# Bias sum and head maxima of the second attention, one VectorE operation per head

### What is the reference?

```python
def _L1_xattn_ref(query, key, value, key_padding_mask, Wq, ..., logit_scale, bias_table):
    q = proj(query, Wq, bq)                       # (32, 16, 128, 8)
    k = proj(key, Wk, bk)                         # (32, 16, 77, 8)
    v = proj(value, Wv, bv)
    scale = base_scale * jnp.minimum(jnp.exp(logit_scale), 4.0)
    scores = jnp.einsum('bhqd,bhkd->bhqk', q, k) * scale[None, :, None, None]
    scores = scores + _rel_bias(bias_table, tq, tk)[None]
    scores = jnp.where(key_padding_mask[:, None, None, :], neg, scores)
    attn = jax.nn.softmax(scores, axis=-1)
    out = jnp.einsum('bhqk,bhkd->bhqd', attn, v)
    ...
x = x + jnp.tanh(g_xattn[1]) * _L1_xattn_ref(_layernorm(x), ctx, ctx, mask, ...)
x = x + jnp.tanh(g_ffn[1]) * _L1_ffn_ref(_layernorm(x), ...)
```

### What was edited?

The two stages `bias(h)` and `maxima(h)` become one. It loops over the eight heads of the half; each operation adds scores (from PSUM) and bias and accumulates the maximum. For the first half sum and maximum are negated (scale -1, minimum), and ScalarE's exponential takes its input with scale -1. The semaphores `mx` and `lo` go; `sb` is signalled by the last of the eight operations. The stage stands where `bias(h)` stood in VectorE's list.

```diff
@@ -1308,7 +1308,7 @@
     bSS = m["banks"][:, 0:2, 0:HG * SK]
     NHF = 2
     HH = NH // NHF
-    s = sems("d", "set x2 x2b own mv2 inv nb2 xn2 xT xTs q qs kb vp sc sb mx su lo ex pT pTs pv os oT "
+    s = sems("d", "set x2 x2b own mv2 inv nb2 xn2 xT xTs q qs kb vp sc sb su ex pT pTs pv os oT "
                   "ao aT aTs y x3 mv3 nb3 xn3 zT zTs sg oh f mc pk tr res")
     st_o = [sem(f"d_out{u}") for u in two]
     l_y = [sem(f"d_y{u}") for u in two]
@@ -1455,9 +1455,10 @@
 
         def exps(h):
             def stage(b, u):
-                act.wait_ge(s["lo"], 1 * b + h + 1)
+                act.wait_ge(s["sb"], NHF * b + h + 1)
                 for head in range(h * HH, (h + 1) * HH):
-                    last = nc.scalar.activation(SC[u][:, head, :], SC[u][:, head, :], ACT.Exp, bias=top[u][:, head:head + 1])
+                    last = nc.scalar.activation(SC[u][:, head, :], SC[u][:, head, :], ACT.Exp, bias=top[u][:, head:head + 1],
+                                                scale=-1.0)
                 last.then_inc(s["ex"], 1)
             return stage
 
@@ -1553,18 +1554,14 @@
                 dve.wait_ge(s["sc"], N * b + 2 * h + 2)
                 if h == 0:
                     wait(dve, s["pT"], N * (b - 1))
-                k = slice(h * HH, (h + 1) * HH)
-                half = lambda t: t.rearrange("p (c h) k -> p c h k", c=2)
-                nc.vector.tensor_tensor(half(SC[u][:, k, :]), bSS.rearrange("p c (h k) -> p c h k", h=HG),
-                                        half(biasQ[:, k, :]), ALU.add).then_inc(s["sb"], 1)
-            return stage
-
-        def maxima(h):
-            def stage(b, u):
-                dve.wait_ge(s["sb"], NHF * b + h + 1)
-                k = slice(h * HH, (h + 1) * HH)
                 wait(dve, s["su" if h else "ex"], b - 1)
-                nc.vector.tensor_reduce(top[u][:, k], SC[u][:, k, :], AX.X, ALU.max, negate=(h == 0)).then_inc(s["mx" if h else "lo"], 1)
+                for head in range(h * HH, (h + 1) * HH):
+                    first = head % HG * SK
+                    last = nc.vector.tensor_tensor_reduce(
+                        out=SC[u][:, head, :], in0=bS[head // HG % 2][:, first:first + SK], in1=biasQ[:, head, :],
+                        scale=1.0 if h else -1.0, scalar=NEG if h else -NEG, op0=ALU.add, op1=ALU.max if h else ALU.min,
+                        accum_out=top[u][:, head:head + 1])
+                last.then_inc(s["sb"], 1)
             return stage
 
         def mix(b, u):
@@ -1619,8 +1616,8 @@
         pipeline(dve, B, [
             (shared(3), 1), (shared(11), 4), (shared(9), 3), (stats2, 0), (mix, 3), (shared(4), 1), (shared(0), 0),
             (shared(10), 3), (shared(1), 0), (shared(7), 2), (shared(6), 2), (pick, 5), (narrow, 5), (bias(0), 1),
-            (maxima(0), 1), (residual, 3), (shared(2), 0), (shared(8), 2), (shared(5), 1), (stats3, 3), (bias(1), 1),
-            (choose, 4), (maxima(1), 1)])
+            (residual, 3), (shared(2), 0), (shared(8), 2), (shared(5), 1), (stats3, 3), (bias(1), 1),
+            (choose, 4)])
 
     def pool_program(pool):
         pool.wait_ge(s["set"], 1)
@@ -1681,7 +1678,7 @@
         inv3 = inv_std((mv3, v3e, nm3, r3, nb3, "mv3", "nb3", "xn3"))
 
         def subtract(b, u):
-            pool.wait_ge(s["mx"], b + 1)
+            pool.wait_ge(s["sb"], NHF * b + NHF)
             k = slice(HH, NH)
             nc.gpsimd.tensor_tensor(SC[u][:, k, :], SC[u][:, k, :],
                                     top[u][:, k].rearrange("p (h o) -> p h o", o=1).to_broadcast([128, HH, SK]),
```

### Where does the old version spend its time?

How to read it: one execution, slowest core, us unless ns; L and a number is a source line. 1 busy time by engine, 2 the same in 40 slices (tenths; PEclk the granted TensorE clock), 3 DMA queues, 4 the chain that set the end, 5 groups by cost and what they waited for, 6 DMA issues and landing times. The chain is left out here.

```text
span 480.6 us, 12305 instructions
## 1 busy us (share of the span) xinstructions
PE 435.7 (91%) x3340; PEld 296.8 (62%) x3340; DVE 350.0 (73%) x1146; ACT 305.1 (63%) x981; POOL 341.9 (71%) x789
## 2 busy tenths in 40 slices
PE   5968786878999999958999999999999999999972
PEld 5868785654666666646665666666656666666641
DVE  2989999837643444415689989989999899898862
ACT  2746675431225555516778888788788887887840
POOL 6565677877764555556488888888888888888630
PEclk9989899878999999979899999999999999999997
DMA  8985380013213343110000000000000000000000
GB/s 224 200 129 147 92 249 17 24 39 79 58 45 105 106 121 89 51 40 11 8 12 18 19 23 13 24 24 13 24 20 16 25 13 23 24 19 8 12 12 12
DMA packets 34052, 26.30 MB, mean 55 GB/s; under 512 B 8113, under 2 KB 31281, under 8 KB 33953
## 3 DMA queue, kind: packets, MB, share of 16 engines
q1 hardware_dynamic: 30992, 20.00, 17.0%
q0 software_dynamic: 2272, 4.67, 2.9%
q10 hardware_dynamic: 720, 0.83, 0.7%
HBM read 17.42 MB, written 8.39 MB: 54 GB/s over the span
## 5 line engine op out<-in xcount | busy, mean ns | idle before, releaser
L1460 ACT ACTIVATE wgu<-wgu,top 128x77 f32<-128x77 f32 x256 | 67.2, 354 | 0.0
L1427 PE MATMUL bank<-w,xn3T 128*128 128x512 f32 x128 | 65.3, 591 | 0.0
L1037 POOL DMA_INDIRECT routed<-ys,to x39 | 37.4, 960 | 30.7 <-issue 20.2
L1558 DVE TENSOR_TENSOR wgu<-bank,biasQ 128x616 f32<-128x616 f32 x64 | 49.9, 780 | 5.4 <-PE bank L1358 5.4
L1368 PE MATMUL bank<-cst,wgu 128*128 128x128 f32 x320 | 50.9, 274 | 1.3 <-ACT wgu L1460 1.2
L1567 DVE TENSOR_REDUCE top<-wgu 128x8 f32<-128x616 f32 x64 | 50.9, 795 | 1.2
L1470 ACT ACTIVATE PRT<-bank 128x512 f32<-128x512 f32 (+1 forms) x128 | 48.0, 426 | 0.9 <-PE bank L1368 0.7
L1358 PE MATMUL bank<-KB,QT 32*128 32x308 f32 x256 | 44.0, 421 | 0.0
L1236 DVE TENSOR_TENSOR hid<-actg,bank 128x256 f32<-128x256 f32 x39 | 16.4, 421 | 37.6 <-ACT actg L1150 37.6
L1686 POOL TENSOR_TENSOR wgu<-wgu,top 128x616 f32<-128x616 f32 x32 | 39.2, 1225 | 5.2 <-DVE top L1567 5.0
L1103 PE MATMUL bank<-wgu,xsT 128*128 x78 | 40.3, 598 | 0.4 <-ACT xsT L1145 0.4
(11 more groups left out here) (234 smaller groups left out, 1205.1 us busy)
## 6 DMA issues: line engine op xcount, KB each, us to landing
xs<-sorted_x SPq DMA_DIRECT2D x39, 64.5 KB, 1.9
wgu<-in_wgu SPq DMA_DIRECT2D x4, 512.0 KB, 4.5
y<-routed SPq DMA_DIRECT2D x32, 64.0 KB, 1.8
out<-res SPq DMA_DIRECT2D x32, 64.0 KB, 1.7
ctxT<-in_ctxT SPq DMA_DIRECT2D x16, 77.0 KB, 3.7
mask<-in_mask SPq DMA_DIRECT2D x16, 77.0 KB, 4.2
wdn<-in_wdn SPq DMA_DIRECT2D x2, 512.0 KB, 4.7
X<-in_x SPq DMA_DIRECT2D x1, 768.0 KB, 5.8
```

The costliest lines, as they stand in the source:

```text
L1037: nc.gpsimd.indirect_dma_start(routed, bass.IndirectOffsetOnAxis(ap=to[:, t:t + 1], axis=0), ys[t % WAYS][:, :], None).then_inc(st_y[t % W ...
L1427: nc.tensor.matmul(bF[:, :], xn3T[u][:, :], w2[:, first:first + HT, :], start=False, stop=True).then_inc(s["f"], 1)
L1460: last = nc.scalar.activation(SC[u][:, head, :], SC[u][:, head, :], ACT.Exp, bias=top[u][:, head:head + 1])
L1558: nc.vector.tensor_tensor(half(SC[u][:, k, :]), bSS.rearrange("p c (h k) -> p c h k", h=HG), half(biasQ[:, k, :]), ALU.add).then_inc(s["sb ...
```

### What were the times without the change?

| what | before |
|---|---|
| time, median of 3 runs | 484.62 us (483.55 to 484.79) |
| profiled execution, its own time | 482.38 us |
| its span | 480.6 us |
| mean granted TensorE clock | 0.961 |
| busy: PE, PEld | 435.7, 296.8 us |
| busy: DVE, ACT, POOL | 350.0, 305.1, 341.9 us |

### What did the forecast say?

A full TensorE-VectorE ring of 7.38 us a batch was taken as the bound; eight 0.25 us steps against 0.79 us delay the bank release 1.2 us, over 32 batches 39 us, to about 524 us; range about 505 to 550 us.

### What happened to the run time?

Run time went up by 3.0%.

The changed kernel takes 497.61 us (median of 4 runs, 494.67 to 499.36) against 484.09 us before on the same occasions: 1.0303 times as long, 95% interval 1.0253 to 1.0353. It is 13.5 us slower.

The account below looks back on a forecast made before the run.

Parts of the forecast that it names:

- the ring over the score matmuls that the forecast had in mind: TensorE's head transposes, VectorE up to the first half's bias sum, TensorE's next score matmuls: said to set 7.38 us a batch.
- Eight steps of 0.25 us make the release 1.2 us later.: First half's fused operations: about 2.0 us against the wide sum's 0.79, so the PSUM banks are released about 1.2 us later.
- Both arcs are full: TensorE's and VectorE's ways between head transposes and score matmuls have no slack; lengthening the first half's bias sum lengthens every batch.
- The second half is no help: Second half's maxima reach GpSimd earlier, but that wait was said not to be in the ring; no size given.
- VectorE's own sum agrees in sign: VectorE's work per batch: sixteen steps take 4.0 us where two sums and two maxima took about 3.1, so also slower.
- The range: Total time by length of one fused step: 0.17 us gives about 505 us, 0.33 us about 550 us.
- the forecast's own sum: Release of the first half's banks about 1.2 us later, over 32 batches 39 us, to about 524 us.
- The exponentials start at about the same time as before: The first half's exponentials were said to start about when they did before the change.
- The other side (a step near 0.10 us): Fused steps near 0.10 us: batch stays 7.38 us, VectorE gains over 1 us a batch, about 482 us; chance faster 0.05.

### Why the forecast had the side right and the size wrong

The main cause of the 13.5 us (7.39 us a batch became 7.91) is that the eight operations end 0.56 us later than the wide sum did, and this does two things. It releases the two PSUM banks late, so TensorE's next score matmuls start late: about 0.30 of the 0.52 us a batch. And it pushes two operations of VectorE and GpSimd on top of each other: the other 0.22 us. For that second effect something else counts as well: the maxima no longer stand between the sum and VectorE's next operation, `residual`, which starts GpSimd's chain. So `residual` comes 0.26 us sooner after the stage begins (1.27 against 1.53 us) while the scores come 0.30 us later (1.55 against 1.25), and what hangs on the one meets what hangs on the other.

The second part is shown by a run of its own. `choose` is VectorE's stage that finds the highest of eight values in each row and writes its number as 128x3 bits. Its last operation, the bits, started in the old kernel 0.24 us before GpSimd's key expansion (which spreads a batch's keys over the heads) and took 0.16 us. In the changed kernel it starts 0.3 to 0.4 us after the expansion does and ends only with it (median 0.40 us, 0.30 to 0.45), and TensorE's query matmuls wait for the bits in both kernels, because they write the PSUM bank that `choose` reads. With the key expansion held back until the bits were made, the bits took 0.16 us, a batch 7.69 us and the kernel 491.1 us, 6.6 less than the changed one.

The first part is read from the trace of that same run: its way from the score matmuls to the head transposes is back at 3.75 us, the old kernel's, and the 0.30 us left lie between the head transposes and the next score matmuls, 3.94 us against 3.64. No run took the late release away while the expansion was held back, so this part is measured in the trace and not by an edit.

With the queries released as soon as `choose` had read the bank, and the change otherwise whole, the kernel took 486.4 us, 1.0082 times the old one in place of 1.0303. Those 11 us are not all loss of the change, as the old kernel's queries waited for the bits as well, until 0.15 us after they ended.

The Trainium skill, SBUF — State Buffer, section "Who interferes with whom", states that a VectorE operation with two SBUF inputs and a GpSimd operation that reads SBUF exclude each other for their whole length. By that rule the bits had to wait for the expansion; the trace agrees, to 0.03 us, in every kernel in which the bits began during the expansion, and the reduction ahead of them, with one input, kept its 0.16 us inside it. The same section and VectorE: DVE Perf Modes, section "What auto-detection actually checks", let a tensor_scalar with a single SBUF source use both ports too, where source and destination have equal outer dimensions, here 3; the changed kernel with the bits made by a tensor_scalar from one wide input (496.5 us) agrees: the bits took 0.41 us and ended with the expansion.

How it closes into a ring, and gives the numbers of five kernels: GpSimd's chain starts with VectorE's operation `residual`, which stands right behind the first half's stage (GpSimd adds a bias to its output, then one stream addition, then the inverse deviation). The key expansion begins 2.66 to 2.68 us after `residual` starts in all of them, the kernel before included. Where the bits end with it, the rest of the way (queries, head transposes, VectorE's chain) leads to the next first-half stage about 6.64 us after `residual` began (medians 6.64 and 6.65). That stage then lasts 1.27 us fused, or 1.53 us as wide sum and wide maximum. So the period is 7.91 us with the first half fused (measured 7.91 with both halves, with the first alone, 494.4 us in all, and with the banks released one by one), and 8.17 us with it wide (measured 8.18 with the second half alone fused, 506.4 us, and with the old wide operations but the next scores held until the first half's maxima, 504.1 us). In the kernel before the bits slipped through ahead, and the ring was not closed: 7.39 us. With the expansion held back it is open again, and the ring over the score matmuls that the forecast had in mind sets 7.69 us.

Point by point:

- *What bounds.* The forecast named a ring between TensorE and VectorE with the first half's bias sum in it. Right that the batch is a ring, and that banks released later would lengthen it. It left out that the other arc (one of the two ways that make up the ring), from the scores to the head transposes, ran over `choose` and beside GpSimd. That arc grew by 0.23 us.
- *"Eight steps of 0.25 us make the release 1.2 us later."* This is the step that failed, the size of the late release. One operation followed the other after 0.16 us, with the accumulator's reading hidden beside the next operation; the stage ends 0.56 us later than the wide sum did, not 1.2. I took the step of another operation of that shape (0.21 us) and added to it for the maximum.
- *"Both arcs are full"*, so all of the delay was to reach every batch. This failed too. The 0.46 us that TensorE's weight load idled on the bias sum was taken for a wait of TensorE. Its matmuls before it ended only then: the sum had been ready 0.32 us before the score matmuls, against 0.06 us now. So of 0.56 us only 0.28 got through on this path. With the first half's two banks released one by one, the first after four of the eight operations, nothing came back (499.7 us, still 7.91 us a batch), but the matmuls behind the second bank started no earlier there.
- *"The second half is no help"*, said as if it were no harm. Fusing it alone cost 23 us (506.4 against 483.1 us), the most of all: its eight steps take 0.58 us longer than the wide sum, `choose` stands right behind and began 0.37 us later, and the bits took 0.58 us.
- *"VectorE's own sum agrees in sign"* was wrong. Sixteen steps of 0.16 us are 2.6 us, less than the old 3.1; VectorE's busy time fell by 3 us, and it idled 0.88 us a batch on the head transposes.
- *The range*, "a step of 0.17 us gives about 505 us, one of 0.33 us about 550 us", doesn't come out of the forecast's own sum, which gives 503 and 544 us.
- *Luck.* That sum, with the measured step of 0.16 us, gives about 500 us, near the measured 497.6. This is chance: it lets a delay of 0.49 us through whole, where 0.28 us got through, and leaves out the 0.23 us that the collision adds to the other arc, and the two nearly cancel.
- *The exponentials start at about the same time as before*: 1.77 us after the stage begins, before 1.76. Right.
- *The other side (a step near 0.10 us).* Not met, but the fused stage is 0.26 us shorter than sum and maximum together, and that gain shows wherever the ring is closed.

What stays open: no run removed the late release of the banks while the collision was out of the way, and none gave the old kernel the early signal. With the queries released early the arc from head transposes to scores is 3.95 us against 3.64 in the kernel before (3.92 in the changed one), its other arc 3.59 against 3.74. That the late banks cost this rest, 0.15 us a batch, is the likely reading. Against an old kernel with the same signal the change might cost up to 0.31 us a batch, an estimate from 3.95 less 3.64.

### What carries over to other kernels?

Where an operation replaces two that signalled apart, ask first what waited for the earlier signal and what stands behind the stage in the queue; the busy time may fall and the kernel still lose. In a tight ring a few tenths of a microsecond can move two operations of VectorE and GpSimd from beside to on top of each other, and a tiny operation then costs the length of its neighbour: compare durations of unchanged lines before and after (here 0.16 and 0.30 to 0.45 us). Signal a bank free when it has been read, not when the stage that read it is finished, and try the same signal on the old kernel before crediting it with the loss. Take a weight load's idle time for slack of the matmuls only after looking where the matmuls before it end.

### What did the runs show of the hardware?

- A 128x77 f32 operation from PSUM and SBUF that also writes out a minimum or maximum shows 235 ns and an accumulator reading of 83 ns, but in a row they come every 0.16 us.
- A VectorE operation of 128x3 elements took 0.16 us where it began clear of GpSimd's 0.70 us key expansion, and 0.30, 0.40, 0.41 and 0.58 us where it began during it, always ending with it. The fused operations, with one input in PSUM, ran beside GpSimd's operations with their step unchanged (0.15 to 0.17 us in nearly all of them, 0.22 to 0.39 in a few).
- A VectorE reduction of 128x8 to 128x1 elements, one input, kept its 0.16 us where it began during the same expansion.
- Adding a wait to GpSimd made the changed kernel faster (497.6 to 491.1 us).
